# Output stores of the second half of the sequence: issued by SyncE instead of ScalarE

**Profile.** The page is one execution under the profiler, slowest core; times in us unless marked ns, Lnnn a source line. Parts: engine busy times, 40 slices in busy tenths (PEclk is TensorE's granted clock), DMA queues, the critical chain, the costliest instruction groups (busy, mean ns, idle before and its releaser), DMA issues.

```text
span 2326.2 us, 61624 instructions
## 1 busy us (share of the span) xinstructions
PE 2169.9 (93%) x15101; PEld 1882.4 (81%) x15101; DVE 1652.8 (71%) x3359; ACT 1478.4 (64%) x4354; POOL 1175.6 (51%) x1862
## 2 busy tenths in 40 slices
PE   5777878999999999999999999999999999999999
PEld 2222226888888888888888888889999999999999
DVE  4999304777777777777777777667777777777776
ACT  4556556777777777777777677545555555555555
POOL 0995503666666666666666666433333333333332
PEclk9999999999999999999999999999999999999999
DMA  8999999999999999999999999889999899989997
GB/s 313 415 410 396 399 357 332 311 321 326 315 310 313 327 315 323 318 317 319 315 317 326 304 312 318 256 247 268 274 277 268 267 269 273 272 264 274 272 275 230
DMA packets 337444, 716.26 MB, mean 308 GB/s; under 512 B 39554, under 2 KB 170884, under 8 KB 337412
## 3 DMA queue, kind: packets, MB, share of 16 engines
q1 hardware_dynamic: 282116, 514.54, 72.5%
q10 hardware_dynamic: 55296, 201.35, 21.7%
HBM read 395.92 MB, written 319.82 MB: 308 GB/s over the span
## 4 chain that ended last, share of the span: by engine, by line
PE 52%; DMA 18%; SPq 8%; issue 7%; DVE 6%; ACT 5%; ACTq 5%; DVEq 0%
PE bank L907 11%; DMA toep<-k_scratch 11%; PE bank L908 10%; PE bank L909 10%; PE bank L952 6%; PE bank L944 6%; PE bank L889 5%; PE bank L876 3%; DMA row_x<-in_x 3%; SPq L339 3%; DVE decay L810 3%; SPq L355 2%; ACTq L522 2%; ACT row_y L547 2%; DMA decay<-x_scratch 2%
## 5 line engine op out<-in xcount | busy, mean ns | idle before, releaser
L798 DVE TENSOR_TENSOR u_lo<-bank,u_hi 128x512 fp32r<-128x512 f32 x512 | 352.2, 688 | 212.6 <-ACT u_hi L604 209.0
L907 PE MATMUL bank<-t_hi,u_hi 128*128 128x256 f32 x1024 | 361.8, 353 | 40.3 <-DMA toep<-k_scratch 39.4
L952 PE MATMUL bank<-toep,u_odd 128*128 128x128 f32 x2048 | 393.2, 273 | 0.0
L810 DVE COPY_PREDICATED decay<-mask,bank 128x512 f32<-128x512 uint8 x512 | 379.3, 741 | 14.0 <-PE bank L909 4.3
L547 ACT ACTIVATE row_y<-bank 128x512 f32<-128x512 f32 x512 | 301.6, 589 | 133.5 <-ACT row_y L547 47.5
L490 POOL TENSOR_TENSOR x_lo<-row_x,x_hi 128x256 fp32r<-128x256 f32 x496 | 371.5, 779 | 0.0
L804 DVE TENSOR_TENSOR s_lo<-state,s_hi 128x128 fp32r<-128x128 f32 x768 | 238.0, 310 | 163.5 <-ACT s_hi L616 160.5
L876 PE MATMUL bank<-row_x,w_sel 128*128 128x512 f32 x528 | 266.1, 631 | 90.9 <-DMA row_x<-in_x 51.3
L467 POOL TENSOR_TENSOR outer<-par 128x256 f32<-128x256 f32 x512 | 315.3, 637 | 20.5
L464 POOL COPY par<-table 128x71 f32 (+1 forms) x256 | 62.3, 243 | 514.1 <-PE bank L909 514.1
L613 ACT ACTIVATE state<-bank 128x128 f32<-128x128 f32 x768 | 211.4, 275 | 168.4 <-PE bank L909 150.5
(11 more groups left out here) (139 smaller groups left out, 5437.7 us busy)
## 6 DMA issues: line engine op xcount, KB each, us to landing
row_x<-in_x SPq DMA_DIRECT2D x256, 512.0 KB, 6.6
x_scratch<-row_y ACTq DMA_DIRECT2D x256, 512.0 KB, 5.7
decay<-x_scratch SPq DMA_DIRECT2D x256, 512.0 KB, 5.9
out<-decay SPq DMA_DIRECT2D x128, 512.0 KB, 4.7
out<-decay ACTq DMA_DIRECT2D x128, 512.0 KB, 5.6
b_scratch<-b_mat SPq DMA_DIRECT2D x128, 256.0 KB, 6.5
t_hi<-k_scratch SPq DMA_DIRECT2D x256, 128.0 KB, 4.8
t_lo<-k_scratch SPq DMA_DIRECT2D x256, 128.0 KB, 4.6
```

The source lines that it names most:

```text
L798: v.tensor_tensor(u_lo[j % 2][:, blocks, :], t_bank[q][:, :].rearrange("s (k b) -> s k b", b=B), u_hi[j % 2][:, blocks, :].bitcast(fp32), ...
L810: v.copy_predicated(tile[j][:, cols], mask[:, seg * SEG + q * BANK:seg * SEG + (q + 1) * BANK], y_bank[q][:, :]).then_inc(y_taken, 1)
L907: mm(to, w_hi, m_hi, start=start, stop=False, skip_group_check=True)
L952: mm(y[:, P:CHUNK], u_odd[i][:, c, :], toep[j][:, P - 1::-1], start=False, stop=True, skip_group_check=True)
```

**Starting point.**

| | before |
|---|---|
| time, median of 3 runs (range) | 2328.0 us (2326.89 to 2330.33) |
| the profiled execution's own time | 2328.0 us |
| span in the profile | 2326.2 us |
| TensorE busy | 2169.9 us (93%) |
| VectorE busy | 1652.8 us (71%) |
| ScalarE busy | 1478.4 us (64%) |
| GpSimd busy | 1175.6 us (51%) |
| queue of SyncE (q1): packets, MB, share of 16 engines' span | 282116, 514.54, 72.5% |
| queue of ScalarE (q10): packets, MB, share of 16 engines' span | 55296, 201.35, 21.7% |

**Computes.**

```python
# x (128, 128, 2048), cond and length one integer for each batch element b
x = x + einsum('bct,bcd->bdt', x, weights[cond])       # each b has one of 16 matrices
# for each channel h: a causal convolution with kernel K[h], of length 2048
dtA = A * dt[:, None]                                  # A, C: 64 complex modes of a channel
K = 2.0 * einsum('hn,hnl->hl', C * (exp(dtA) - 1) / A, exp(dtA[:, :, None] * arange(2048))).real
u = x * (arange(2048) < length[:, None])[:, None, :]
y = irfft(rfft(u, n=4096) * rfft(K, n=4096), n=4096)[..., :2048] + u * D[:, None]
out = x + y * mask[:, None, :]
```

**Modification.** In the second half (`seg == 1`) the store of a finished channel to `out` is issued by SyncE, behind the load of the edge state of channel k + 2 and ahead of the x1 load of the next iteration, instead of by ScalarE behind its last work on the channel. In the first half SyncE issued it already, at the same place of its stream. The wait ahead of the store (both masked copies of the channel are made) moves with it. Nothing else changes: same stores, sizes, tiles and semaphores.

```diff
@@ SyncE, channels
                     if then and then[0] == 1:
                         load_edge(k + 2, j2)
-                    if seg == 0:
-                        store_x2(seg, k, j)
+                    store_x2(seg, k, j)
@@ ScalarE
-            def store_x2(seg, k, j):
-                act.wait_ge(y_taken, k * NQ + NQ)
-                act.dma_start(out[:, bass.ds(k - seg * H, 1), seg * SEG:(seg + 1) * SEG].rearrange("b a t -> b (a t)"), tile[j]).then_inc(x2_stored[j], 16)
@@ ScalarE, channels
                     if with_rows:
                         take_row(k + ROWS_FIRST, j, 1, row_bank)
                         store_row(k + ROWS_FIRST, j, 1, k + AHEAD)
-                    if seg == 1:
-                        store_x2(seg, k, j)
```

**Outcome.** The kernel now needs 0.95% more time.

| | before | with the change |
|---|---|---|
| time, median (range) | 2329.16 us (2326.89 to 2333.03, 4 runs) | 2349.58 us (2347.74 to 2350.81, 4 runs) |
| ratio to before | | 1.0095, 95% interval 1.0072 to 1.0118 |
| the profiled execution's own time, span | 2328.0, 2326.2 us | 2358.94, 2357.1 us |

The kernel became slower by about 20 us.

A forecast was written before the change was run, and what follows sets the result against it. The prediction took TensorE to bound the second half, about 760 of 2326 us. Late x1 loads costing 6 us against up to 4 us won gave about +2 us: 2330 us, range 2323 to 2352.

The forecast's parts named there:

- Bound by TensorE in the second half, ScalarE has room: Second half of the sequence: TensorE sets the pace, busy 298.44 of 300 us; ScalarE is busy only 169.93 of 300.
- at most some 4 us were to be won: Second half: at most the 1.56 us that TensorE idles in 300 could come back, 4 us in all.
- SyncE issues the load about 0.85 us later and keeps about 1 us: SyncE's stream, second half: x1 load goes from 1801.44 to about 1802.3; b load still ends about 1 us before edge load.
- A landing near the old median: x1 load behind the store in one queue: same DMA engines as before, so landing stays near the median of 5.4 us.
- 4 waits for the load: Before the change, TensorE waited for such a load only 4 times, 3.0 us in all.
- One channel in six is late by 0.3 us: Second half, x1 loads: perhaps one channel in six late by about 0.3 us, 128/6 x 0.3 = 6 us.
- the 6.2 us from issue to transposes: Second half: time the x1 load has to land before its transposes shrinks from 7.1 to 6.2 us.
- The sum: Whole kernel: 6 us lost to late loads against up to 4 us won, about +2 us.
- within 0.2%: Whole kernel: time within 0.2% of before, chance 0.52, against faster 0.13 and slower 0.35.
- The rival: Second half: in-order queue lands every load 0.6 us late, half lengthens each period, 38 us, 2366 us; no separate chance given.

**Why the time went up, and where the prediction was right and wrong.**

**The cause.** In the second half the load of an x1 tile, needed by TensorE's transposes some 7 us later, came too late. The change put the wait for the masked copies and the issue of the output store ahead of that load in SyncE's stream. So the load was issued about 0.8 us later on average. The 512 KB store now went out more than 0.5 us ahead of it in every channel looked at; before, it had gone out 0.2 to 0.45 us behind it in 67 of 119 channels and within 0.2 us of it in 42. With the store ahead the load took 6.2 us to land where it had taken 4.9. Together that used up the 2.0 us that it had in hand: landing to use went from 1.99 to 0.13 us in the median, and a channel from 6.28 to 6.51 us. The time went from 2329.16 to 2349.58 us, ratio 1.0095 (1.0072 to 1.0118).

**What shows it.** With ScalarE's stores left alone and only the load made as late, by the same wait and a store of 4 bytes, the kernel already took 1.0070 (1.0049 to 1.0091) of the time before, and the load landed after 6.1 us. With every store issued by SyncE as in the change, but the load handed to ScalarE and issued early, it took 0.9977 (0.9957 to 0.9996), and TensorE's waits for this load fell to 0.2 us. So a store issued by SyncE is no cost by itself; being ahead of the load is. That run gave the load more time than it had before the change (8.2 us from issue to use, not 7.0), and took one issue per channel off SyncE again, so it does not price a fuller stream of SyncE apart. The kernel before shows the order's effect unaided: its landings of the load were 4.4 us with the store 0.2 us or more behind, 5.4 within 0.2 us, and 6.5 in the 10 channels with the store that far ahead, which hold 6 of its 7 late loads.

A ScalarE freed earlier is not the cause. With it VectorE was busier (228.75 of 300 us, not 216.10, with fewer instructions; its `s_lo` took 380 ns on average over the whole run, not 310). But with ScalarE left to store half or all of each tile and the load late, VectorE was busy 214.70 and 212.22 us and the kernels were 1.34% and 0.70% slower; with the load issued early by ScalarE, VectorE was busy 230.33 us and nothing was lost.

**Bound by TensorE in the second half, ScalarE has room: right.** With TensorE busy 298.44 of 300 us, at most some 4 us were to be won, and the change won none of it; the kernel whose load ScalarE issued early came to 299.44 of 300 us and 5 us under the kernel before.

**SyncE issues the load about 0.85 us later and keeps about 1 us: right.** The time from edge load to x1 load rose from 0.77 to 1.60 us on average, and SyncE still waited 1.36 us per channel.

**"A landing near the old median": wrong, and the step that failed.** The prediction's argument was that store and load share the same DMA engines anyway, so the queue changes nothing. The queue indeed changed little: behind the store the load landed after 6.1 to 6.2 us with the store in its own queue, split over both, or wholly in the other. But sharing the engines did not mean sharing them evenly. The transfer issued 0.2 us or more ahead went first: as the load moved from ahead of the store to behind it, it lost 1.3 us and the store, at 3.9 for 5.6 us, won 1.7. The timeline showed that order before the change (load at 1801.44, store at 1801.82), and the prediction worked out the new one without giving it a price. It also took 5.4 us, the median of loads and stores together, as the load's landing; the load's own was 4.9. And it counted 4 waits for the load, of the transposes' matmuls alone; 7 loads of 118 came late.

**"One channel in six is late by 0.3 us", 6 us in all: wrong by that term.** With landings of 6.2 us against the 6.2 us from issue to transposes that the prediction had worked out, about one load in two was late: 65 of 114 loads landed within 0.25 us of their transposes. Channels grew by 0.23 us on average, not 0.05. The sum said +2 us, the measurement is +20; the time stayed within the range given, 2323 to 2352 us, near its upper end, but "within 0.2%" had been called likeliest. That it fell into the range is owed to the range's width, not to the sum.

**The rival, every load landing 0.6 us late behind the store in one queue, half of which lengthens each period, for 38 us: right that late landings cost time, 38 us where it was 20.** The reason given for it, the order within one queue, was not the one: the late landings came as well over two queues. The landing grew by 1.3 us and the issue was late by 0.8, of which 0.23 us per channel stayed; that half of a lateness stays, no run shows.

The Trainium skill, page "DMA: Bandwidth & Descriptors", section "Queues, rings and completion order", says that each DMA engine takes turns between the queues for which it has work, but drains a whole packet, typically some 9 to 17 descriptors, before it turns to the next. An estimate from that, if a row of 4 KB is one descriptor: 512 KB over 16 engines are 8 rows for each engine, which would fit in one such packet, so that taking turns would leave the order of issue as it is. This case's traces agree where the two were issued 0.2 us or more apart over two queues: the second transfer's rows started when the first's were nearly done. Issued closer together, rows of both moved in the same half microseconds; how an engine makes up its packets, no run here shows.

**What stays open.** In every run the later issue (0.8 us) and the longer landing (1.3 us) came together, so what each costs alone is not shown. The change cost 0.95%, the kernel before with the same wait and a 4-byte store 0.70%; their intervals overlap. The rest may be the 0.16 us by which the load went out sooner in the latter (1.44 against 1.60 us behind the edge load), or something of the one queue. The store issued half by SyncE and half by ScalarE cost 1.34% and by its interval can't be told from the change. With all stores on SyncE and the x1 load moved ahead of the edge load there, 0.39% (0.21 to 0.58) was left, and TensorE waited for edge states instead (11.2 us in 23 named waits); SyncE's wait for a free tile (1.4 us per channel) had held those loads back. That this is all of the 0.39%, and none of it the one queue, is not shown.

**What to carry to other kernels.**

Before a transfer is put ahead of another in an issuing engine's stream, read from the timeline what the second one has in hand between landing and use, and take off it both the later issue and a longer landing: a 512 KB store issued about 0.5 us ahead added 1.2 to 1.3 us to the landing of a 512 KB load here, in the same queue or in another. Idle time of the issuing engine (1.36 us per channel here) and a compute engine that waits for nothing both hide this, as the load's margin is in no busy share. Here moving work off an engine that wasn't the limit gained nothing, and what stood behind the moved work in the new stream paid.

**What the runs showed of the hardware that was not expected.**

- Two transfers of 512 KB issued about 0.5 us apart through two different queues did not share the 16 DMA engines evenly: the first landed after 3.8 us, the second after 6.1. In one queue the same pair took 3.9 and 6.2 us.
- In the kernel before, over two queues, a store 0.2 to 0.45 us behind the load gave landings of 4.4 us (load) and 5.7 us (store), the load's rows moving first; issues less than 0.2 us apart gave 5.4 and 5.3 us, rows of both moving side by side. The medians over all channels, 4.9 and 5.6 us, are a mixture of these.
- Three ways to issue the same bytes in the second half (store ahead, load ahead, load by ScalarE) differed by 1.0095, 1.0039 and 0.9977 in time, with 0.88 to 0.91 of the DMA engines' time busy in all of them (1700 to 2300 us).
